# Local attention with the probabilities of two key blocks folded into one before they are transposed, and scores computed as 64x64 tiles over 192 keys

**Trace summary.** How to read it: one execution, slowest core, us unless ns; L and a number is a source line. 1 busy time by engine, 2 the same in 40 slices (tenths; PEclk the granted TensorE clock), 3 DMA queues, 4 the chain that set the end, 5 groups by cost and what they waited for, 6 DMA issues and landing times.

```text
span 3445.3 us, 80516 instructions
## 1 busy us (share of the span) xinstructions
PE 3331.9 (97%) x24412; PEld 2585.0 (75%) x24412; DVE 2360.8 (69%) x7850; ACT 2128.0 (62%) x5246; POOL 2109.8 (61%) x2124
## 2 busy tenths in 40 slices
PE   5999999799999999999999999999999999999998
PEld 3666666477777787878777777787777787778777
DVE  5999999556666666666666666666666666666664
ACT  3556555366666666666666666666666666666665
POOL 3888888555555555555555556666666666666664
PEclk8999999899999999999999999999999999999999
DMA  7111111000000000000000001111111111111110
GB/s 225 57 44 44 46 44 43 27 21 23 23 23 23 21 24 22 23 23 23 23 23 23 23 23 35 35 35 36 35 36 35 36 35 36 35 36 35 36 35 29
DMA packets 152912, 124.76 MB, mean 36 GB/s; under 512 B 22564, under 2 KB 148888, under 8 KB 152224
## 3 DMA queue, kind: packets, MB, share of 16 engines
q1 hardware_dynamic: 146352, 110.67, 10.5%
q10 hardware_dynamic: 6128, 8.86, 0.8%
HBM read 77.44 MB, written 42.02 MB: 35 GB/s over the span
## 4 chain that ended last, share of the span: by engine, by line
PE 80%; DVE 9%; issue 7%; POOL 2%; DMA 1%; DVEq 0%; ACT 0%; SPq 0%; POOLq 0%; ACTq 0%
PE bank L534 26%; PE bank L708 18%; PE bank L541 12%; PE bank L716 10%; PE bank L688 7%; PE bank L668 7%; DVE shared L1023 2%; DVE a_den L1012 1%; DVE z L978 1%; DVE a_den L1010 1%; DVE a_moments L1043 1%; DVE a_moments L967 1%; DVE shared L1004 1%; DVE gated L1038 0%; POOL shared L1220 0%
## 5 line engine op out<-in xcount | busy, mean ns | idle before, releaser
L1269 POOL TENSOR_TENSOR shared<-shared,share_of 128x512 f32<-128x512 f32 x512 | 522.0, 1040 | 1011.0 <-DVE share_of L1121 1011.0
L534 PE MATMUL bank<-WQKV,xT 128*128 128x512 f32 x1536 | 706.0, 596 | 1.0 <-ACT xT L731 1.0
L708 PEld LDWEIGHTS bank<-zT,W 128*128 128x128 f32 x5632 | 648.9, 192 | 61.0 <-issue 59.8
L731 ACT ACTIVATE shared<-bank 128x512 f32<-128x512 f32 (+1 forms) x640 | 347.6, 553 | 519.7 <-PE bank L541 378.0
L708 PE MATMUL bank<-zT,W 128*128 128x128 f32 x5632 | 649.6, 275 | 0.9 <-ACT zT L891 0.9
L871 ACT ACTIVATE shared<-shared,negmax 128x256 f32<-128x256 f32 x1024 | 506.0, 496 | 1.6
L534 PEld LDWEIGHTS bank<-WQKV,xT 128*128 128x128 f32 x1536 | 283.4, 191 | 256.1 <-issue 247.7
L1256 POOL TENSOR_TENSOR rnorm<-clamped,HALF 128x8 f32<-128x8 f32 x256 | 420.3, 1642 | 76.2 <-DVE clamped L1094 64.3
L1112 DVE CUSTOM_DVE_ANT_0 shared<-bank,MASK 128x256 f32<-128x256 f32 x1024 | 375.6, 421 | 71.7 <-issue 71.7
L1109 DVE MEMSET spare<- 128x1 f32 x512 | 30.2, 59 | 417.8 <-PE bank L668 412.8
L541 PEld LDWEIGHTS bank<-IDENT,shared 128*128 128x128 f32 x2176 | 249.4, 141 | 82.8 <-DVE shared L1017 64.6
(11 more groups left out here) (132 smaller groups left out, 6145.9 us busy)
## 6 DMA issues: line engine op xcount, KB each, us to landing
X<-xl_rows SPq DMA_DIRECT2D x128, 128.0 KB, 2.2
X<-in_x SPq DMA_DIRECT2D x64, 128.0 KB, 2.2
x_tiles<-ax SPq DMA_DIRECT2D x64, 128.0 KB, 1.7
xl_rows<-axl SPq DMA_DIRECT2D x64, 128.0 KB, 1.7
XS<-xl_rows SPq DMA_DIRECT2D x128, 64.0 KB, 2.1
xm_rows<-X SPq DMA_DIRECT2D x128, 64.0 KB, 1.6
xs<-xm_rows SPq DMA_DIRECT2D x128, 64.0 KB, 1.8
xl_rows<-X SPq DMA_DIRECT2D x64, 128.0 KB, 1.7
```

Source lines behind the costliest of these rows:

```text
L534: mm = nc.tensor.matmul(held(tile, key)[:, 0:cols], lhsT[c], rhs[c], start=(c == 0), stop=(c == len(lhsT) - 1))
L708: mm = nc.tensor.matmul(held(tile, key)[:, k * P:(k + 1) * P], W1[:, tile.l, c, at:at + P], zT[:, c], start=(c == 0), stop=(c == KC - 1))
L731: return nc.scalar.activation(dst, src, ACT.Copy)
L1269: G.tensor_tensor(probs, probs, share_of[:, h:h + 3:2].unsqueeze(2).to_broadcast((P, 2, 2 * WINDOW)), ALU.mult).then_inc(done[f"share{b}"], 1)
```

**Timings so far.**

| | us | share of the span |
|---|---|---|
| time, median of 3 | 3447.11 | |
| the profiled execution's own time | 3447.14 | |
| its span | 3445.3 | |
| TensorE matmul busy | 3331.9 | 97% |
| TensorE weight load busy | 2585.0 | 75% |
| VectorE busy | 2360.8 | 69% |
| ScalarE busy | 2128.0 | 62% |
| GpSimd busy | 2109.8 | 61% |
| TensorE on the chain that ended last | | 80% |

**Task.**

```python
WINDOW, HEADS, DIM_HEAD, DEPTH = 128, 8, 64, 2
bk, bv = look_around(bk), look_around(bv)        # the window before, then this one: 256 keys
sim = jnp.einsum('bhwid,bhwjd->bhwij', bq, bk)
mask = (i < j) | (i > j + WINDOW) | (j == -1)
sim = jnp.where(mask, -jnp.finfo(sim.dtype).max, sim)
attn = jax.nn.softmax(sim, axis=-1)
out = jnp.einsum('bhwij,bhwjd->bhwid', attn, bv)
```

**Patch.** Scores: a head's 128 queries are computed in two halves of 64, each against the 192 keys that lie from its own start on, as tiles of 64 rows by 64 columns of the array. For this the key ring holds the older block first and the newer second, and ScalarE copies newer to older at each tile (age_k). The part of a score bank that is no longer written is set to zero once at the start and masked afterwards.

Probabilities: after the exponential, the older block's columns beyond the diagonal are copied over the newer block's under a mask (in invert), so that one block of 128x128 holds both. That block alone is transposed, 8 transposes for a tile instead of 16, in two banks instead of four. Afterwards VectorE parts it again: a product with a triangular mask for the newer keys and a predicated copy for the older ones. The diagonal of the older block, which has no room in the folded one, is brought in by GpSimd (diagonal). The order lists, the depths (up to 5 instead of 4) and the assignment of PSUM banks are new as well; the four copies of transposed probabilities, two on ScalarE and two on VectorE, are gone. The lists are not shown in full.

```diff
 ORDER_L = {
-    "PE": [(1, "turn_q"), (3, "turn_z"), (2, "weigh3"), (2, "weigh0"), (2, "weigh1"), (2, "weigh2"), (1, "score0"),
-           (1, "score1"), (0, "turn_x"), (2, "project_o"), (0, "project_k"), (3, "widen0"), (3, "widen1"), (3, "widen2"),
-           (1, "turn_p3"), (0, "project_q"), (0, "project_v"), (0, "turn_k"), (3, "narrow"), (1, "turn_p0"), (1, "turn_p1"),
-           (1, "turn_p2")],
+    "PE": [(2, "turn_p0"), (5, "widen2"), (3, "project_o"), (0, "turn_x"), (1, "turn_q"), (2, "turn_p1"), (0, "project_k"),
+           (5, "narrow"), (4, "turn_z_first"), (1, "ready_score"), (4, "turn_z_last"), (1, "score"), (2, "weigh2"),
+           (2, "weigh0"), (2, "weigh1"), (2, "weigh3"), (0, "project_v"), (0, "turn_k"), (0, "project_q"), (4, "widen0"),
+           (4, "widen1")],
...
-            def score(g, tile):
-                after(pe, done["keep_q"], tile)
-                after(pe, done["keep_k"], tile)
-                for e in range(2):
-                    claim(pe, tile, f"sim{2 * g + e}")
-                for k in range(2):
-                    for e in range(2):
-                        rows = slice(e * LD, (e + 1) * LD)
-                        mm = nc.tensor.matmul(held(tile, f"sim{2 * g + e}")[:, k * 2 * WINDOW:(k + 1) * 2 * WINDOW], qT[rows, 2 * g + k],
-                                              kring[tile.seq][rows, 2 * g + k].rearrange("p o t -> p (o t)"),
-                                              start=True, stop=True)
...
-            def turn_p(p, tile):
-                after(pe, done[f"share{p}"], tile)
-                turn(tile, f"p{p}", [pr[p][:, k] for k in range(4)]).then_inc(filled[f"p{p}"], 1)
+            def ready_score(tile):
+                for p in range(PAIRS):
+                    claim(pe, tile, f"sim{p}")
                 after(pe, done["keep_q"], tile)
+                after(pe, done["keep_k"], tile, per=2)
+
+            def score(tile):
+                for g in range(2):
+                    for k in range(2):
+                        for half in range(2):
+                            for e in range(2):
+                                rows = slice(e * LD, (e + 1) * LD)
+                                queries = slice(half * LD, (half + 1) * LD)
+                                keys = kring[tile.seq][rows, 2 * g + k].rearrange("p o t -> p (o t)")[:, half * LD:half * LD + 3 * LD]
+                                at = k * 2 * WINDOW + half * LD
+                                mm = nc.tensor.matmul(held(tile, f"sim{2 * g + e}")[queries, at:at + 3 * LD], qT[rows, 2 * g + k, queries],
+                                                      keys, start=True, stop=True)
...
+            def turn_p(g, tile):
+                for p in (2 * g, 2 * g + 1):
+                    after(pe, done[f"share{p}"], tile)
+                turn(tile, f"p{g}", [pr[p][:, 2 * k + 1] for p in (2 * g, 2 * g + 1) for k in range(2)]).then_inc(filled[f"p{g}"], 1)
...
+            def age_k(tile):
                 after(act, filled[last_score], tile, back=STREAMS)
...
+                copy(kring[tile.seq][:, :, 0], kring[tile.seq][:, :, 1]).then_inc(done["keep_k"], 1)
...
-            def keep_p(b, tile):
-                after(act, filled[f"p{b}"], tile)
-                after(act, done[f"weigh{b}"], tile, back=1)
-                first_use(act, tile)
-                copy(flat(pT[b]), held(tile, f"p{b}")[:]).then_inc(done[f"keep_p{b}"], 1)
...
+            for k in range(BANKS):
+                ins = V.memset(bank[k][:], 0.0)
...
             def invert(b, tile):
                 after(dve, done[f"exp{b}"], tile)
                 after(dve, done[f"share{b}"], tile, back=1)
                 h = heads_of(b)[0]
-                V.reciprocal(share_of[:, h:h + 3:2], den[:, h:h + 3:2]).then_inc(done[f"invert{b}"], 1)
+                V.reciprocal(share_of[:, h:h + 3:2], den[:, h:h + 3:2])
+                old, new = (pr[b].rearrange("p (e b) t -> p e b t", e=2)[:, :, age] for age in range(2))
+                V.copy_predicated(new, as_bits(BEYOND, 2), old).then_inc(done[f"invert{b}"], 1)
...
-                V.tensor_copy(pT[b].rearrange("p a t -> p (a t)"), held(tile, f"p{b}")[:]).then_inc(done[f"keep_p{b}"], 1)
+            def keep_p(g, tile):
+                after(dve, filled[f"p{g}"], tile)
+                for p in (2 * g, 2 * g + 1):
+                    after(dve, done[f"weigh{p}"], tile, back=1)
+                after(dve, done[f"diagonal{g}"], tile, per=2)
                 first_use(dve, tile)
+                got = held(tile, f"p{g}").rearrange("p (a t) -> p a t", a=4)
+                V.tensor_tensor(pTnew[g], got, CAUSAL[:].unsqueeze(1).to_broadcast((P, 4, P)), ALU.mult)
+                V.copy_predicated(pTold[g], as_bits(LATER, 4), got).then_inc(done[f"keep_p{g}"], 1)
...
+            def diagonal(b, tile):
+                after(pool, done[f"share{b}"], tile)
+                for p in (b // 2 * 2, b // 2 * 2 + 1):
+                    after(pool, done[f"weigh{p}"], tile, back=1)
+                first_use(pool, tile)
+                old = pr[b].rearrange("p (e b) t -> p e b t", e=2)[:, :, 0]
+                k = 2 * (b % 2)
+                G.tensor_tensor(pTold[b // 2][:, k:k + 2], old, IDENT[:].unsqueeze(1).to_broadcast((P, 2, P)), ALU.mult).then_inc(done[f"diagonal{b // 2}"], 1)
```

More of the change, by code:

```diff
@@ L63 @@
 ORDER_L = {
-    "SP": [(0, "load"), (4, "store"), (2, "shift"), (2, "late")],
-    "PE": [(1, "turn_q"), (3, "turn_z"), (2, "weigh3"), (2, "weigh0"), (2, "weigh1"), (2, "weigh2"), (1, "score0"),
-           (1, "score1"), (0, "turn_x"), (2, "project_o"), (0, "project_k"), (3, "widen0"), (3, "widen1"), (3, "widen2"),
-           (1, "turn_p3"), (0, "project_q"), (0, "project_v"), (0, "turn_k"), (3, "narrow"), (1, "turn_p0"), (1, "turn_p1"),
-           (1, "turn_p2")],
[L69 to L76, removed]
+    "SP": [(0, "load"), (3, "shift"), (3, "late"), (5, "store")],
+    "PE": [(2, "turn_p0"), (5, "widen2"), (3, "project_o"), (0, "turn_x"), (1, "turn_q"), (2, "turn_p1"), (0, "project_k"),
+           (5, "narrow"), (4, "turn_z_first"), (1, "ready_score"), (4, "turn_z_last"), (1, "score"), (2, "weigh2"),
+           (2, "weigh0"), (2, "weigh1"), (2, "weigh3"), (0, "project_v"), (0, "turn_k"), (0, "project_q"), (4, "widen0"),
+           (4, "widen1")],
+    "ACT": [(0, "age_k"), (2, "exp3"), (5, "gelu"), (0, "keep_x"), (1, "keep_q"), (0, "square_k"), (4, "affine"), (1, "exp0"),
+           (1, "exp1"), (0, "keep_v"), (0, "keep_k"), (1, "exp2"), (0, "square_q"), (2, "keep_o")],
[4 rows of a table added]
+           (0, "root_k"), (0, "add_k"), (0, "scale_k"), (3, "root_x"), (5, "finish"), (1, "share0"), (1, "share1"),
+           (1, "diagonal0"), (1, "diagonal1")],
 }
@@ L102 @@
               "sim0": "max0", "sim1": "max1", "sim2": "max2", "sim3": "max3", "p0": "keep_p0", "p1": "keep_p1",
-              "p2": "keep_p2", "p3": "keep_p3", "o": "keep_o", "wo": "add_o", "z": "affine", "ag0": "gate", "ag1": "gate",
+              "o": "keep_o", "wo": "add_o", "z": "affine", "ag0": "gate", "ag1": "gate",
               "ag2": "gate", "nw": "add_f"}
@@ L109 @@
 SIGNALS_L = ["keep_x", "square_k", "square_q", "keep_v", "keep_k", "keep_q", "exp0", "exp1", "exp2", "exp3", "keep_p0", "keep_p1",
-             "keep_p2", "keep_p3", "keep_o", "affine", "gelu0", "gelu1", "gelu2", "rotate_k", "summed_k", "sum_k", "rotate_q",
+             "keep_o", "affine", "gelu0", "gelu1", "gelu2", "rotate_k", "summed_k", "sum_k", "rotate_q",
              "add_q", "summed_q", "sum_q", "max0", "max1", "max2", "max3", "invert0", "invert1", "invert2", "invert3", "add_o",
              "stats", "norm", "gate", "add_f", "add_k", "root_k", "scale_k", "root_q", "scale_q", "share0",
-             "share1", "share2", "share3", "root_x", "add_b2", "gated", "finish", "weigh0", "weigh1", "weigh2", "weigh3", "other_mask"]
+             "share1", "share2", "share3", "root_x", "add_b2", "gated", "finish", "weigh0", "weigh1", "weigh2", "weigh3", "other_mask",
+             "diagonal0", "diagonal1"]
 SEGMENTS_A = [(0, 0, None), (0, 1, 4), (0, 4, None), (0, 5, 8), (0, 8, None)]
@@ L231, in adaln_block @@
         PARITY = sb("PARITY", [P, 2])
-        MASK = sb("MASK", [P, 4, WINDOW])
+        MASK = sb("MASK", [P, 5, WINDOW])
+        LATER, BEYOND = sb("LATER", [P, P]), sb("BEYOND", [P, P])
         HALF = sb("HALF", [P, 1])
@@ L282, in adaln_block @@
         pr = [carve(512 * b, 4, WINDOW) for b in range(PAIRS)]
-        pT = [carve(2048 + 512 * b, 4, P) for b in range(PAIRS)]
+        pTold, pTnew = ([carve(2048 + 1024 * k + 512 * g, 4, P) for g in range(2)] for k in range(2))
         oT = carve(4096, PAIRS, P)
@@ L313, in adaln_block @@
         consts_ready, factors_ready, rows_moved = sem("consts_ready"), sem("factors_ready"), sem("rows_moved")
-        WEIGHT_LOADS, LAYER_LOADS = 7, 12 * DEPTH + 5
+        WEIGHT_LOADS, LAYER_LOADS = 7, 12 * DEPTH + 6
         ROWS_STORED = 2 * DEPTH + 1
-        NCONST = 6 + 2 * DEPTH
```

(115 more changed lines are left out.)

**Predicted.** TensorE was taken to bound the layer phase; 0.87 us from transposes and 0.1 us from scores make about 1.0 us a tile, 125 us in all, less 5 us given back, for 3327 us, between 3255 and 3415.

**Effect.** New time over old: 0.9644, so faster.

The kernel after takes 3326.12 us, the median of 4 runs (3322.77 to 3327.88), against 3446.06 us before; the ratio is 0.9644, 95% interval 0.9632 to 0.9657 (the quotient of the two medians is 0.9652). That is 0.9 us from the forecast of 3327 us. The sum behind the forecast was not as good as its end, as the rows show.

What follows compares the result with a forecast made beforehand.

Steps and rivals of the forecast that it cites:

- TensorE sets the pace of the layer phase: Layer phase: TensorE busy 694.26 of 700 us in a late stretch, VectorE 455.95, ScalarE 451.77, GpSimd 434.10.
- The 8 transposes saved: Probability transposes on TensorE: 8 of 16 go from every tile at 109 ns each, 0.87 us a tile, 112 us over the run.
- The gain on the scores: Score passes on TensorE, 32 of 192 columns instead of 16 of 256: almost no gain, counted as 0.1 us a tile.
- near the rate at which passes can follow each other: Weighing's 59 ns a pass on TensorE, read as near a limit; at that rate 32 score passes take 1.90 us.
- By columns alone: Score passes on TensorE, four side by side: 1.45 us instead of 1.93; worked out but not used.
- The strongest way to the slower side: Scores 2.9 us if quarters sharing a bank go in twos, plus stalls 0.3 us a tile: about 3495 us; slower, chance 0.13.
- The added work: Off TensorE: VectorE +3.0 us to 16.9 us a tile, GpSimd +2.9 to 16.1; both fit in 20.3 us.
- The 5 us given back for waits and the deeper drain: Whole run: 5 us allowed as loss for waits and the deeper drain, set against the 125 us gain.

**Why the prediction came out right, by two errors that cancelled.**

The main cause: the kernel became 120 us faster (3446.06 to 3326.12 us) because TensorE, which sets the pace of the layer phase without a break, makes fewer and better packed passes for each of the 128 tiles. The straight period, the median time in the trace from one tile's residual addition to the next one's, fell from 21.42 to 20.12 us. With the score passes alone put back to 64x128 weights over 256 keys the kernel took 3386.6 us and 20.59 us a tile; with 8 transposes a tile added alone it took 3431.0 us and 21.00 us a tile; with both it took 3490.6 us (one run), and 21.46 us a tile, within 0.05 us the period of the kernel before. So 0.87 us of a tile's saving is the fold of the probabilities, 0.47 us is the scores, and the new order of the steps and the new banks give nothing to the straight period.

Point by point:

- That TensorE sets the pace of the layer phase was right. Cutting the added work of VectorE and GpSimd to one column left the straight period at 20.12 us.
- The 8 transposes saved, forecast at 0.87 us a tile, measured 0.87 us. A row of the kernel before with 18 transposes in 1.97 us was enough for it.
- The gain on the scores was forecast at 0.1 us a tile and measured 0.47 us. This step failed. The prediction had seen the weighing take 59 ns a pass and read that as near the rate at which passes can follow each other, so that 32 passes could not take less than 1.90 us. It is no such rate: the 32 score passes took 1.46 us, 46 ns each. The starts in the trace show what it is. The score passes start in fours, 6.5 ns apart, a new four every 163 ns; the weighing starts in twos, 6.5 ns apart, every 109 ns; the scores of before started in twos every 216 ns. That is 192, 128 and 256 columns at 0.85 ns a column: passes on different parts of the array run side by side, each set takes the time of its columns, and the number of passes hardly counts. By columns alone, which the prediction also worked out (1.93 x 0.75 = 1.45 us), the scores would have been right to 0.01 us.
- The Trainium skill says this in "TensorE: Matmul & The Clock Gate", "Measured speedup vs the span model": packed matmuls take the time of one and about 4 ns for each further one. The trace agrees in kind, with 6.5 ns between the starts here.
- The strongest way to the slower side that the prediction named was quarters that share a PSUM bank going two at a time, 2.9 us for the scores. It did not happen: the halves of the queries write the same bank at different partitions, and the four run together.
- The added work, +3.0 us a tile on VectorE and +2.9 us on GpSimd, off the path, was right in size: in the late stretch VectorE had 599.17 of 700 us, 17.2 us a tile (16.9 forecast), and GpSimd 563.26 us, 16.2 us a tile (16.1 forecast).
- The 5 us given back for waits and the deeper drain were the second step that failed; about 42 us were lost. The time to fill the longer chain of steps grew by 12.6 us and the drain by 5.1 us. The distances of tiles took 24.6 us more beyond the straight periods: at each of the twelve turns, where the instruction streams jump back in their loops every eight tiles, TensorE waits 2.2 us instead of 1.5 us (26.9 against 17.6 us in all), and about 6 us behind a turn it waits again, 12.9 us in all, for a gate product of VectorE, for which it did not wait there before. With the added work of VectorE and GpSimd cut to one column only 9.5 us of the 42 came back: the turns and the draining stayed as they were, and behind a turn GpSimd's scaling of the probabilities was then late instead.

So about 1.3 us a tile, 165 us, was won where 125 us was forecast, and 42 us was given back where 5 us was forecast. The number was hit to 0.9 us because the two errors have the same size, which is luck.

What stays open: most of the giving back did not depend on how much the other engines do. That leaves the deeper lists as the cause of the longer filling and draining, which fits their depths (the output projection comes one slot later and the end of the feed-forward two) but was argued and not tried. For the second wait two things in the new tables come into question, and neither was undone: for the tile behind a turn the bank table has the second transposes follow a gate product, and the gate products are now the 4th, 5th and 7th of VectorE's 21 steps where they were the 14th to 16th. The wait at a turn itself was 26 to 28.5 us in all in every variant of the kernel after, whatever the load of VectorE and the pace of TensorE. In the traces of all six kernels the DMA queue for instructions moves 16 KB at each of the twelve turns, which lands 1.9 to 2.2 us before TensorE goes on; so the wait looks like one for instructions. After the start of that transfer TensorE had about 1.6 us of work left before the change and about 0.9 us after it, and this difference is most of the 0.8 us by which the wait grew. Why it has less work left there is open, and no variant changed it.

**What to carry to other kernels.**

Cost packed matmul passes by columns times passes over the number of parts of the array that run together, and check it with two rows of different column counts before reading a rate limit out of one of them: 59 ns for 128 columns on two parts was no floor, since 192 columns on four parts took 46 ns. When the engine that sets the pace is made faster, count separately what is paid once or once a loop turn (filling, draining, turns); here it took back a quarter of the gain, while in straight running the two savings came through but for 0.05 us a tile. A variant with the savings put back and the additions kept is a good test: its period shows whether the account of the savings is complete.

**What was not expected of the hardware.**

A predicated copy of 256 elements whose mask and data both lie in SBUF took between 0.42 and 0.92 us in the stretch from 2000 to 2960 us. Two of them in a row in the timeline of VectorE in the kernel after, and what GpSimd did at that time:

```profile
2513.26 0.45 DVE L1161 COPY_PREDICATED shared<-BEYOND,shared 128x256 f32<-128x256 int32 x1
...
2513.70 0.87 DVE L1161 COPY_PREDICATED shared<-BEYOND,shared 128x256 f32<-128x256 int32 x1
```

```profile
2512.67 0.73 POOL L1340 TENSOR_TENSOR X<-X,LATE 128x256 f32<-128x256 f32 x1
2513.48 0.79 POOL L1342 TENSOR_TENSOR X<-X,LATE 128x256 f32<-128x256 f32 x1
2514.23 2.22 POOL L1314 TENSOR_TENSOR shared<-shared,share_of 128x512 f32<-128x512 f32 x2
```

The first one met the last 0.14 us of a product of GpSimd, the second one started with 0.56 us of the next product still to run. What counts is which engine was first. Of the 188 copies in that stretch 69 started with GpSimd idle and took 0.42 to 0.44 us, though in 61 of them a product of GpSimd began. The 109 that started with more than 0.12 us of a product still to run took that rest and 0.30 to 0.32 us more, every one of them, as if they did their work behind it. The other way round, GpSimd's product L1308 took 1.22 us when it began under a copy and 1.04 us when it did not. How far the two overlap in the trace doesn't tell it: 47 copies that L1308 covered by four fifths took 0.43 us. The other predicated copy, of 512 elements with its data in PSUM, took 0.72 us either way. The Trainium skill, "GPSIMD Engine Reference", "Specifications", says that GpSimd shares its interfaces to SBUF with VectorE and that instructions of VectorE with two inputs in SBUF contend for them; the trace agrees for the copy with both in SBUF. It cost nothing in straight running here, since VectorE does not set the pace, but it would on a path through VectorE.

The change between shapes of the array seems to have a price. The projection that follows the weighing takes 1.91 us for 4 passes and one of the same shape that follows transposes 1.72 us, and the second set of score passes starts 212 ns after the first instead of 163 ns. The Trainium skill, "TensorEngine Tiling (Array Packing)", "Key Properties", says that a change of the tiling drains TensorE; the 0.19 us behind the weighing agrees with it.
